# One Trainium2 kernel: GpSimd's arithmetic moved to VectorE and to accumulating DMAs, LoRA weights loaded from tile 28 on

## The chip, the cores and the metric

The kernel runs on the 8 cores of one Trainium2 chip. Each core takes 4 of the 32 batches and all of the weights, and the cores exchange nothing. The metric is device time in microseconds of the slowest core. A core has TensorE (PE in the profile; PEld is its weight load), VectorE (DVE), ScalarE (ACT), GpSimd (POOL) and SyncE (SP), which here only issues DMAs.

## The reference, cut to what is computed

Per batch `b` of 32, with `x[b]` of 128 x 2048, all in float32:

```
att   = softmax(MLP(cond_128))                 # 8 numbers per batch
y[b]  = (sum_k att[b,k] weight[k]) @ x[b] + (att @ bias_k)[b]      # 128x128 @ 128x2048, bias per row
base  = y @ W_base.T + b_base                  # 2048 -> 2048
w     = sparsemax(y @ W_router.T + b_router)   # 8 experts
h     = y @ lora_A                             # 8 experts x rank 16 = 128 columns
out   = x + base + sum_e (h_e * w_e) @ lora_B_e
```

The kernel computes `x @ W` first and mixes the 128 rows afterwards, so that a bias per row of `y` becomes (bias of the row) x (column sum of `W`). It therefore needs the column sums of all weights.

## The kernel before, in words

The weight columns are laid side by side: 136 for LoRA's A and the router, then 2048 for the base, 2184 in all. They are cut in 5 blocks of 438 or 436 columns (`BLOCKS`, `WIDTH`, `LAST` = 4), and each block in 16 chunks of 128 contraction rows (`CHUNKS`), which makes 80 weight tiles, numbered `g` = 0 to 79. For every tile:

- SP loads it into one of 6 raw buffers (`load_w`, L222; it waits until tile `g - 6` has been split and summed),
- ScalarE rounds it (`hi_w`, L307) once TensorE has used the tile 16 places earlier, since `w_hi` and `w_lo` are rings of 16,
- VectorE subtracts to get the low part (`lo_w`, L391, recorded at L384),
- somebody adds it to the column sum: VectorE (`add_w`, L404) for tiles below 32 (`DVE_SUMS` = 2 blocks), GpSimd (L290) from 32 on,
- TensorE does 12 matmuls with it (4 batches x 3 products, `split_product`, L589 to L591), a "chunk".

Each engine runs one fixed list. In loop step `q` ScalarE and VectorE handle tile `q + 16` (`RING`), and TensorE chunk `q`. Block 0 holds the routing columns, and this makes the order around the change:

- TensorE, after chunk 22 (`LOW_AT` = 6 of block 1), multiplies the 136 routing columns; after chunk 26 (`HWT_AT` = 10) it waits for `hw_ready` and makes 4 transposes (L699); after chunks 28, 29, 30 and 31 (`MIX0_AT`) it makes the outputs of block 0 (`output`, L640), which need all of LoRA's B (`x_split`, `NX`) and `hwt_split`.
- VectorE, at `q` = 18, that is after tile 34, runs `route()` (L469 to L511, ends in `hw`). At `q` = 22, after tile 38, it makes `hwt_lo`. At `q` = 23 it runs `add_agg(0)` (L513), at 24 to 27 `finish(0, b)` (L522).
- LoRA's B comes in 4 pieces of 256 KB through the x buffers: SP issues piece `i` behind tile `LORA_AFTER + i`, and ScalarE and VectorE split it behind the same tile (`hi_x`, `lo_x`; the profile calls the low part `b_lo`). `LORA_AFTER` is 34, so VectorE has the first piece's `lo_x(16)` directly ahead of `route()`.
- The residual rows of x (`res`, two buffers) are loaded per block behind tiles 30, 32, 48, 64 and 78 (`RES_AFTER`). The bias row of the base, broadcast to 128 partitions (`bias_bc`, 1 MB, L249), is loaded behind tile 28, and GpSimd adds it to `res` (`add_bias`, L273) 8 tiles behind each residual load. `add_agg(n)` on VectorE waits for that (`res_biased`).

In the last block TensorE goes batch by batch, and the outputs follow one another.

Of the kernel before, what the change touches and what calls it, by code (L numbers as in the profile page):

```python
# [19 lines left out]
DOUT = 2048  # L20
# [38 lines left out]
MIX_FROM = CHUNKS + 1  # L59


DVE_SUMS = 2

LORA_AFTER, BIAS_AFTER = 34, 28
RES_AFTER = [30] + [(n + 1) * CHUNKS for n in range(1, LAST)] + [NW - 2]

BIAS_AT = {RES_AFTER[n] + 8: n for n in range(LAST)}
WARM_UP = 8


# [17 lines left out]
def build(nc, x_t, x_rows, w_tiles, lora_b, b_base, b_router, weight, bias_k, b2, cond_pack, out):  # L88
    with ExitStack() as ctx:
        def sb(name, shape, dt=F32):  # L90
            return ctx.enter_context(nc.sbuf_tensor(name, shape, dt))

        def sem(name):
            return ctx.enter_context(nc.semaphore(name))
# [17 lines left out]
        x_raw = sb("x_raw", [P, XRAW, TOK])  # L112
        w_raw = sb("w_raw", [P, WRAW, WMAX])
        res = sb("res", [P, 2, BATCH, WMAX])
        bias_bc = sb("bias_bc", [P, DOUT])
        wsum = sb("wsum", [P, 2, WMAX])
        wsum_bc = sb("wsum_bc", [P, 2, WMAX])
        kern = sb("kern", [P, KERN, CH])
# [47 lines left out]
        agg_added = sem("agg_added")  # L166
        final_done = sem("final_done")
        res_in = [sem(f"res_in{s}") for s in range(2)]
        res_biased = sem("res_biased")
        stored = [sem(f"stored{s}") for s in range(2)]  # L170
        bias_in = sem("bias_in")
        pack_in = sem("pack_in")
        small_in = sem("small_in")
        kern_in = sem("kern_in")
# [22 lines left out]
        def sums_after(g):  # L197

            return g // CHUNKS * (CHUNKS - 1) + max(g % CHUNKS, 1)
# [14 lines left out]
        @block.sync  # L214
        def _(sp):
            def load_x(i):
                if i >= XRAW:
                    sp.wait_ge(x_split, i - XRAW + 1)
                src = x_t[i, :, :] if i < CHUNKS else lora_b[:, (i - CHUNKS) * BANK:(i - CHUNKS + 1) * BANK]
                sp.dma_start(x_item(i)[0], src).then_inc(x_raw_in[i % XRAW], 16)  # L220

            def load_w(g):  # L222
                if g >= WRAW:
                    sp.wait_ge(w_split, g - WRAW + 1)
                    sp.wait_ge(wsum_added, sums_after(g - WRAW))
                sp.dma_start(w_item(g)[0], w_tiles[g // CHUNKS][g % CHUNKS, :, :]).then_inc(w_raw_in[g % WRAW], 16)  # L226

            def load_res(n):
                if n >= 2:
                    sp.wait_ge(stored[n % 2], n // 2 * BATCH * 16)  # L230
                sp.dma_start(res[:, n % 2, :, 0:NOUT[n]],
                             x_rows[:, :, BASE[n]:BASE[n] + NOUT[n]].rearrange("b p n -> p b n")).then_inc(res_in[n % 2], 16)

            for g in range(NW):
                if g < CHUNKS:
                    load_x(g)
                load_w(g)
                if g == 1:
                    sp.dma_start(pack[:, :], cond_pack).then_inc(pack_in, 16)
                if g == 3:  # L240
                    sp.dma_start(b2_bc[:, :], b2.partition_broadcast(BATCH)).then_inc(small_in, 16)
                    sp.dma_start(bk[:, :], bias_k).then_inc(small_in, 16)
                    sp.dma_start(brt_bc[:, :], b_router.partition_broadcast(P)).then_inc(small_in, 16)
                if g == 8:
                    sp.dma_start(kern[:, :, :], weight).then_inc(kern_in, 16)
                if LORA_AFTER <= g < LORA_AFTER + LORA_PIECES:
                    load_x(CHUNKS + g - LORA_AFTER)
                if g == BIAS_AFTER:
                    sp.dma_start(bias_bc[:, :], b_base.partition_broadcast(P)).then_inc(bias_in, 16)  # L249
                if g in RES_AFTER:  # L250
                    load_res(RES_AFTER.index(g))

            for n in (LAST - 1, LAST):
                for b in range(BATCH):
                    for i, (c0, c1) in enumerate(pieces(n, b)):
                        sp.wait_ge(final_done, nth(n, b) + i)
                        sp.dma_start(out[b, :, BASE[n] + c0:BASE[n] + c1], res[:, n % 2, b, c0:c1]).then_inc(stored[n % 2], 16)
            for s in range(2):
                stores = sum(len(pieces(n, b)) for n in range(s, BLOCKS, 2) for b in range(BATCH))
                sp.wait_ge(stored[s], stores * 16)  # L260


        @block.gpsimd
        def _(pool):
            nc.gpsimd.memset(ident[:, :], 0.0).then_inc(zeroed, 1)
            pool.wait_ge(zeroed, 1)
            nc.gpsimd.affine_select(out=ident[:, :], in_=ident[:, :], compare_op=ALU.not_equal, fill=1.0,
                                    base=0, pattern=[[-1, P]], channel_multiplier=1).then_inc(consts, 1)
            nc.gpsimd.memset(ranked[:, :, :, :], 0.0).then_inc(consts, 1)
            for e in range(EXP):  # L270
                nc.gpsimd.memset(inv_k[:, e:e + 1], 1.0 / (e + 1)).then_inc(consts, 1)

            def add_bias(n):  # L273
                if n == 0:
                    pool.wait_ge(bias_in, 16)
                pool.wait_ge(res_in[n % 2], (n // 2 + 1) * 16)
                for b in range(BATCH):
                    rows = res[:, n % 2, b, 0:NOUT[n]]
                    nc.gpsimd.tensor_tensor(out=rows, in0=rows, in1=bias_bc[:, BASE[n]:BASE[n] + NOUT[n]], op=ALU.add)\  # L279
                      .then_inc(res_biased, 1)  # L280

            for g in range(DVE_SUMS * CHUNKS, NW):
                n, c = g // CHUNKS, g % CHUNKS
                pool.wait_ge(w_raw_in[g % WRAW], (g // WRAW + 1) * 16)
                if c >= 1:
                    total = wsum[:, n % 2, 0:WIDTH[n]]
                    if c == 1:
                        pool.wait_ge(wsum_split, n - 1)
                    pool.wait_ge(wsum_added, n * (CHUNKS - 1) + c - 1)
                    nc.gpsimd.tensor_tensor(out=total, in0=w_item(g - 1)[0] if c == 1 else total, in1=w_item(g)[0],  # L290
                                            op=ALU.add).then_inc(wsum_added, 1)
                if g in BIAS_AT:
                    add_bias(BIAS_AT[g])
            add_bias(LAST)


        @block.scalar
# [84 lines left out]
        def _(dve):  # L382
# [13 lines left out]
            def add_w(g):  # L396

                n, c = g // CHUNKS, g % CHUNKS
                if c == 0 or n >= DVE_SUMS:
                    return  # L400
                total = wsum[:, n % 2, 0:WIDTH[n]]
                if c >= 2:
                    dve.wait_ge(wsum_added, sums_after(g - 1))
                nc.vector.tensor_tensor(out=total, in0=w_item(g - 1)[0] if c == 1 else total, in1=w_item(g)[0], op=ALU.add)\  # L404
                  .then_inc(wsum_added, 1)

# [105 lines left out]

            def add_agg(n):  # L513

                dve.wait_ge(res_biased, nth(n, BATCH - 1))
                dve.wait_ge(wsum_ready, n + 1)
                for b in range(BATCH):
                    rows = res[:, n % 2, b, 0:NOUT[n]]
# [256 lines left out]
```

## Time and profile before

| | us |
|---|---|
| time, median of 3 runs | 248.77 (248.47 to 249.23) |
| span of the profiled execution, slowest core (core 0) | 246.0 |
| spans of the 8 cores | 240.4 to 246.0 |
| PE busy / PEld busy | 228.6 / 212.8 |
| DVE busy | 150.4 |
| ACT busy | 75.2 |
| POOL busy | 74.8 |
| DMA, mean | 136 GB/s |

A row of a timeline names start, duration, engine, line, operation, what is written from what, and in brackets the idle time before it with what released it. Matmuls are pipelined: each is recorded as 0.36 us, while the next starts 0.20 us after it, so the pace is read from the starts. The median time lies 2.8 us above the profiled span, which holds only what lies between the first and the last instruction.

### The profile page before, as it was taken

What the parts mean: (1) busy time and instruction counts of PE and PEld (TensorE: products, weight loads), DVE (VectorE), ACT (ScalarE), POOL (GpSimd) and SP (SyncE); (2) the same over time, 40 slices, a digit from 0 to 9 for tenths busy, and PEclk for the clock granted to TensorE, in tenths of its full rate; (3) what the DMA queues carried; (4) which work ended last, traced back from release to release, by engine and by line L of the source; (5) the groups of instructions that cost most, each with busy time, mean ns of one, the idle gap of its engine ahead of it and who ended that gap; (6) DMA issues with size and microseconds to landing.
All of it is one profiled execution on the core that took longest, in us unless ns stands there. A gap on an engine that the chain in (4) does not pass through costs nothing.

```text
span 245.9 us, 3168 instructions; the slowest of 8 cores (240.4 to 246.0 us)
## 1 busy us (share of the span) xinstructions
PE 228.6 (93%) x1125; PEld 212.8 (87%) x1125; DVE 150.4 (61%) x265; ACT 75.2 (31%) x140; POOL 74.8 (30%) x80
## 2 busy tenths in 40 slices
PE   7999999999992659999999999999999999999991
PEld 5898989999991549999999999999999999999980
DVE  3588899999969999483957437833334652400002
ACT  4493965351144322140313225111313401000000
POOL 1000000000058995300899834285455000000000
PEclk9999999999999597999999999999999999999997
DMA  6989985468993123428664563345450011100001
GB/s 163 272 237 288 306 253 154 111 196 235 261 276 133 36 73 98 113 75 297 174 195 118 139 208 78 83 134 144 86 208 0 0 73 73 39 0 36 3 36 36
DMA packets 20679, 33.45 MB, mean 136 GB/s; under 512 B 2224, under 2 KB 17848, under 8 KB 20536
## 3 DMA queue, kind: packets, MB, share of 16 engines
q1 hardware_dynamic: 18936, 30.84, 43.4%
q10 hardware_dynamic: 1728, 2.41, 2.7%
q8 instruction: 9, 0.15, 0.3%
q14 instruction: 6, 0.05, 0.1%
HBM read 29.05 MB, written 4.19 MB: 135 GB/s over the span
## 4 chain that ended last, share of the span: by engine, by line
PE 60%; DVE 22%; DMA 9%; ACT 3%; issue 2%; SPq 1%; DVEq 0%
PE ps L589 20%; PE ps L591 20%; PE ps L590 20%; DVE w_lo L384 6%; DVE wsum L404 4%; DMA x_raw<-in_lora_b 3%; DMA x_raw<-in_x_t 3%; DVE mix L460 3%; DMA w_raw<-in_w_tiles 3%; DVE x_lo L384 2%; DVE b_lo L384 1%; DVE wts L506 1%; DVE u_lo L384 1%; ACT x_hi L300 1%; SPq L226 1%
## 5 line engine op out<-in xcount | busy, mean ns | idle before, releaser
L589 PE MATMUL ps<-w_hi,x_hi 128*128 128x436 f32 (+1 forms) x316 | 116.2, 368 | 0.3 <-DVE w_lo L384 0.3
L590 PE MATMUL ps<-w_lo,x_hi 128*128 128x436 f32 (+1 forms) x316 | 114.9, 364 | 0.0
L591 PE MATMUL ps<-w_hi,x_lo 128*128 128x436 f32 (+1 forms) x316 | 114.9, 364 | 0.0
L384 DVE TENSOR_TENSOR w_lo<-w_raw,w_hi 128x436 fp32r<-128x436 f32 (+1 forms) x80 | 64.1, 807 | 44.6 <-ACT w_hi L300 44.5
L300 ACT ACTIVATE w_hi<-w_raw 128x436 fp32r<-128x436 f32 (+1 forms) x80 | 45.3, 570 | 101.7 <-PE ps L591 62.3
L589 PEld LDWEIGHTS ps<-w_hi,x_hi 128*128 128x128 f32 x316 | 60.3, 191 | 4.0 <-DVE w_lo L384 0.5
L591 PEld LDWEIGHTS ps<-w_hi,x_lo 128*128 128x128 f32 x316 | 60.2, 191 | 3.6
L590 PEld LDWEIGHTS ps<-w_lo,x_hi 128*128 128x128 f32 x316 | 60.4, 191 | 3.3
L290 POOL TENSOR_TENSOR wsum<-wsum,w_raw 128x436 f32<-128x436 f32 x42 | 48.5, 1155 | 27.5 <-DMA w_raw<-in_w_tiles 25.2
L290 POOL TENSOR_TENSOR wsum<-w_raw 128x436 f32<-128x436 f32 x3 | 2.9, 960 | 85.1 <-DMA w_raw<-in_w_tiles 85.1
L528 DVE TENSOR_TENSOR res<-ps,res 128x436 f32<-128x436 f32 (+3 forms) x21 | 11.6, 558 | 21.3 <-PE ps L591 20.8
L279 POOL TENSOR_TENSOR res<-res,bias_bc 128x436 f32<-128x436 f32 (+2 forms) x20 | 22.6, 1159 | 0.0
L300 ACT ACTIVATE u_hi<-ps 128x436 fp32r<-128x436 f32 (+1 forms) x20 | 9.4, 536 | 43.2 <-PE ps L591 41.5
L384 DVE TENSOR_TENSOR u_lo<-ps,u_hi 128x436 fp32r<-128x436 f32 (+1 forms) x20 | 11.1, 606 | 15.9 <-ACT u_hi L300 15.9
L404 DVE TENSOR_TENSOR wsum<-wsum,w_raw 128x438 f32<-128x438 f32 x28 | 17.0, 607 | 0.0
L384 DVE TENSOR_TENSOR x_lo<-x_raw,x_hi 128x512 fp32r<-128x512 f32 x16 | 11.0, 684 | 6.5 <-ACT x_hi L300 6.4
L519 DVE SCALAR_TENSOR_TENSOR res<-wsum_bc,mixb,res 128x436 f32<-128x436 f32 (+2 forms) x20 | 13.1, 718 | 1.1 <-ACT wsum_bc L300 1.1
L300 ACT ACTIVATE x_hi<-x_raw 128x512 fp32r<-128x512 f32 x16 | 10.1, 631 | 8.8 <-DMA x_raw<-in_x_t 8.6
L589 PE MATMUL ps<-u_hi,mix_hi 128*128 128x436 f32 (+3 forms) x23 | 7.7, 337 | 3.0 <-issue 3.0
L460 DVE SCALAR_TENSOR_TENSOR mix<-kern,att_bc,mix 128x128 f32<-128x128 f32 x28 | 8.0, 351 | 0.0
L591 PE MATMUL ps<-u_hi,mix_lo 128*128 128x436 f32 (+3 forms) x23 | 7.8, 338 | 0.0
L699 PE MATMUL ps<-ident,hw 128*128 128x128 f32 x4 | 1.1, 435 | 7.2 <-DVE hw L508 7.2
(86 smaller groups left out, 118.2 us busy)
## 6 DMA issues: line engine op xcount, KB each, us to landing
w_raw<-in_w_tiles SPq DMA_DIRECT2D x48, 218.0 KB, 3.2
w_raw<-in_w_tiles SPq DMA_DIRECT2D x32, 219.0 KB, 5.0
x_raw<-in_x_t SPq DMA_DIRECT2D x16, 256.0 KB, 5.9
res<-in_x_rows SPq DMA_DIRECT2D x3, 872.0 KB, 6.0
out<-res SPq DMA_DIRECT2D x7, 218.0 KB, 2.4
bias_bc<-in_b_base SPq DMA_DIRECT2D x1, 1024.0 KB, 6.5
x_raw<-in_lora_b SPq DMA_DIRECT2D x4, 256.0 KB, 7.6
res<-in_x_rows SPq DMA_DIRECT2D x1, 876.0 KB, 8.2
```

The lines of the kernel that those rows point to most:

```text
L226: sp.dma_start(w_item(g)[0], w_tiles[g // CHUNKS][g % CHUNKS, :, :]).then_inc(w_raw_in[g % WRAW], 16)
L279: nc.gpsimd.tensor_tensor(out=rows, in0=rows, in1=bias_bc[:, BASE[n]:BASE[n] + NOUT[n]], op=ALU.add)\
L290: nc.gpsimd.tensor_tensor(out=total, in0=w_item(g - 1)[0] if c == 1 else total, in1=w_item(g)[0], op=ALU.add).then_inc(wsum_added, 1)
L300: return nc.scalar.activation(dst, src, ACT.Copy)
L384: return nc.vector.tensor_tensor(out=out, in0=a, in1=hi.bitcast(F32), op=ALU.subtract)
L404: nc.vector.tensor_tensor(out=total, in0=w_item(g - 1)[0] if c == 1 else total, in1=w_item(g)[0], op=ALU.add)\
L460: nc.vector.scalar_tensor_tensor(out=mix[:, b, :], in0=kern[:, k, :], scalar=coef, in1=mix[:, b, :], op0=ALU.mult, op1=ALU.add).then_inc(m ...
L519: nc.vector.scalar_tensor_tensor(out=rows, in0=wsum_bc[:, n % 2, LEAD[n]:WIDTH[n]], scalar=mixb[:, b:b + 1], in1=rows, op0=ALU.mult, op1=A ...
L528: nc.vector.tensor_tensor(out=rows, in0=ps[:, bank_set, b, LEAD[n] + c0:LEAD[n] + c1], in1=rows, op=ALU.add)\
L589: mm(dst, a_hi, m_hi, start=start, stop=False)
L590: mm(dst, a_hi, m_lo, start=False, stop=False)
L591: return mm(dst, a_lo, m_hi, start=False, stop=stop)
```

## The change

Four edits. VectorE's `add_w` sums the tiles of all five blocks; where it starts a block's sum it waits for the split of the sum two blocks back, as GpSimd did. GpSimd's loop over tiles, `add_bias` and the broadcast bias load go away; in their place GpSimd issues, per block, two DMAs that read the block's columns of `b_base` from HBM, broadcast over 128 partitions and 2 batches, and add them to `res` on the way in (`accum_op`), 10 DMAs in all, each pair behind the landing of its residual load. `add_agg` waits for their semaphores. And LoRA's pieces are loaded and split behind tiles 28 to 31 instead of 34 to 37.

```diff
-DVE_SUMS = 2
-
-LORA_AFTER, BIAS_AFTER = 34, 28
+LORA_AFTER = 28
 RES_AFTER = [30] + [(n + 1) * CHUNKS for n in range(1, LAST)] + [NW - 2]
-BIAS_AT = {RES_AFTER[n] + 8: n for n in range(LAST)}
...
-        bias_bc = sb("bias_bc", [P, DOUT])
...
-        res_biased = sem("res_biased")
+        res_biased = [sem(f"res_biased{s}") for s in range(2)]
...
-                if g == BIAS_AFTER:
-                    sp.dma_start(bias_bc[:, :], b_base.partition_broadcast(P)).then_inc(bias_in, 16)
...
-            def add_bias(n):
-                if n == 0:
-                    pool.wait_ge(bias_in, 16)
+            for n in range(BLOCKS):
                 pool.wait_ge(res_in[n % 2], (n // 2 + 1) * 16)
-                for b in range(BATCH):
-                    rows = res[:, n % 2, b, 0:NOUT[n]]
-                    nc.gpsimd.tensor_tensor(out=rows, in0=rows, in1=bias_bc[:, BASE[n]:BASE[n] + NOUT[n]], op=ALU.add)\
-                      .then_inc(res_biased, 1)
-
-            for g in range(DVE_SUMS * CHUNKS, NW):
-                n, c = g // CHUNKS, g % CHUNKS
-                pool.wait_ge(w_raw_in[g % WRAW], (g // WRAW + 1) * 16)
-                if c >= 1:
-                    total = wsum[:, n % 2, 0:WIDTH[n]]
-                    if c == 1:
-                        pool.wait_ge(wsum_split, n - 1)
-                    pool.wait_ge(wsum_added, n * (CHUNKS - 1) + c - 1)
-                    nc.gpsimd.tensor_tensor(out=total, in0=w_item(g - 1)[0] if c == 1 else total, in1=w_item(g)[0],
-                                            op=ALU.add).then_inc(wsum_added, 1)
-                if g in BIAS_AT:
-                    add_bias(BIAS_AT[g])
-            add_bias(LAST)
+                cols = b_base[BASE[n]:BASE[n] + NOUT[n]]
+                for b in range(0, BATCH, 2):
+                    pool.dma_start(res[:, n % 2, b:b + 2, 0:NOUT[n]],
+                                   cols.unsqueeze(0).unsqueeze(0).broadcast_to([P, 2, NOUT[n]]),
+                                   accum_op=ALU.add).then_inc(res_biased[n % 2], 16)
...
-                if c == 0 or n >= DVE_SUMS:
+                if c == 0:
                     return
                 total = wsum[:, n % 2, 0:WIDTH[n]]
                 if c >= 2:
                     dve.wait_ge(wsum_added, sums_after(g - 1))
+                elif n >= 2:
+                    dve.wait_ge(wsum_split, n - 1)
...
-                dve.wait_ge(res_biased, nth(n, BATCH - 1))
+                dve.wait_ge(res_biased[n % 2], (n // 2 + 1) * BATCH // 2 * 16)
```

## Rows read from the trace of the kernel before

**Rows 1.** Spans of the cores: the shortest, with the mean granted TensorE clock.
```profile
core 6: 240.4 us, clock 0.994
```

**Rows 2.** Waits, core 0: engine, line, awaited; us in total, times, longest.
```profile
PE ps L699 <- DVE hw L508: 7.0, 1, 7.0
PE ps L589 <- issue: 2.6, 1, 2.6
```

**Rows 3.** Windows of core 0: stretch, busy us (count) per engine, clock, DMA share, GB/s.
```profile
80.00:90.00 10.00, 7.53 (x28) 6.70 (x28) 9.96 (x9) 3.42 (x9) 9.86 (x9) 0.66 0.16 45
```

**Rows 4.** Timeline of PE, core 0.
```profile
75.11 0.36 PE L591 MATMUL ps<-w_hi,x_lo 128*128 128x438 f32 x1
82.47 1.12 PE L699 MATMUL ps<-ident,hw 128*128 128x128 f32 x4 [7.01 <-DVE hw L508]
...
97.47 0.30 PE L589 MATMUL ps<-u_hi,mix_hi 128*128 128x302 f32 x1
...
98.30 0.37 PE L589 MATMUL ps<-w_hi,x_hi 128*128 128x438 f32 x1
...
100.70 0.36 PE L625 MATMUL ps<-wsum_hi,ones_r 128*128 128x438 f32 x1
```

**Rows 5.** Timeline of DVE, core 0.
```profile
62.27 0.61 DVE L384 TENSOR_TENSOR w_lo<-w_raw,w_hi 128x438 fp32r<-128x438 f32 x1
...
66.47 0.61 DVE L384 TENSOR_TENSOR w_lo<-w_raw,w_hi 128x436 fp32r<-128x436 f32 x1
...
72.38 0.69 DVE L384 TENSOR_TENSOR b_lo<-x_raw,b_hi 128x512 fp32r<-128x512 f32 x1 [1.44 <-ACT b_hi L300]
72.99 1.15 DVE L483 SCALAR_TENSOR_TENSOR low<-wsum_bc,mixb,ps 128x136 f32<-128x136 f32 x4
...
82.34 1.52 DVE L384 TENSOR_TENSOR w_lo<-w_raw,w_hi 128x436 fp32r<-128x436 f32 x1
...
92.23 0.87 DVE L384 TENSOR_TENSOR hwt_lo<-ps,hwt_hi 128x128 fp32r<-128x128 f32 x4
...
93.54 1.85 DVE L519 SCALAR_TENSOR_TENSOR res<-wsum_bc,mixb,res 128x302 f32<-128x302 f32 x4
```

**Rows 6.** The chain that ended last, core 0: start, us, what.
```profile
63.85 7.84 DMA x_raw<-in_lora_b
```

**Rows 7.** Timeline of ACT, core 0: the rounding of tile 34.
```profile
69.31 0.57 ACT L300 ACTIVATE w_hi<-w_raw 128x436 fp32r<-128x436 f32 x1 [0.89 <-DMA w_raw<-in_w_tiles]
```

**Rows 8.** Timeline of SP, core 0: block 0's residual, tiles 31 and 32, tiles 33 and 34.
```profile
55.33 0.43 SPq L231 DMA_DIRECT2D res<-in_x_rows  x1
58.24 1.38 SPq L226 DMA_DIRECT2D w_raw<-in_w_tiles  x2
...
62.42 1.38 SPq L226 DMA_DIRECT2D w_raw<-in_w_tiles  x2
```

**Rows 9.** Timeline of DVE, core 6: the steps of `route()`.
```profile
71.67 1.15 DVE L483 SCALAR_TENSOR_TENSOR low<-wsum_bc,mixb,ps 128x136 f32<-128x136 f32 x4
...
73.49 1.08 DVE L496 TENSOR_TENSOR ranked<-ranked 128x32 f32<-128x32 f32 x2
74.61 0.19 DVE L496 TENSOR_TENSOR taus<-ranked 128x32 f32<-128x32 f32 x1
...
75.95 1.44 DVE L508 TENSOR_TENSOR hw<-low,wts 128x512 f32<-128x512 f32 x1
```

**Rows 10.** Timeline of PE, core 6: the transposes.
```profile
77.44 0.66 PE L699 MATMUL ps<-ident,hw 128*128 128x128 f32 x4 [1.51 <-DVE hw L508]
```

**Rows 11.** DMA issues, core 0, 50 to 72 us: KB each, median us to landing.
```profile
bias_bc<-in_b_base SPq DMA_DIRECT2D x1, 1024.0 KB, 8.0
...
res<-in_x_rows SPq DMA_DIRECT2D x1, 604.0 KB, 7.5
```

**Rows 12.** Windows of core 0, all engines: columns as in rows 3.
```profile
62.00:76.00 14.00, 13.46 (x73) 12.49 (x72) 10.53 (x24) 5.53 (x10) 4.71 (x5) 1.00 0.95 266
```

**Rows 13.** Windows of core 0, VectorE alone: stretch, busy us (count), clock, DMA share, GB/s.
```profile
110.00:190.00 80.00, 38.77 (x53) 1.00 0.51 143
```

More of the change, by code:

```diff
@@ L168, in build @@
         res_in = [sem(f"res_in{s}") for s in range(2)]
-        res_biased = sem("res_biased")
+        res_biased = [sem(f"res_biased{s}") for s in range(2)]
         stored = [sem(f"stored{s}") for s in range(2)]
-        bias_in = sem("bias_in")
         pack_in = sem("pack_in")
```

## The prediction, made before the changed kernel was run

> **What bounds the kernel now.** Start with the busy times and slices of the page (table above): PE is busy for 93% of the span, so only stretches where it isn't can be won. The slices show three: the first one (loading), the last one (the end of the last batch), and one hole at 75 to 98 us, in which the granted clock falls too. The change touches nothing ahead of 51 us and nothing in the end, so the hole is the subject. The waits say who is late there: PE stands 7.0 us before the transposes of L699 for `hw`, the last product of `route()`, and 2.6 us more before the first output of block 0 [rows 2]. The waits give "issue" for the second, but what that output needs and has not is `hwt_lo`, which VectorE starts only at 92.23 [rows 5]. Behind the idle PE also runs at half its clock for a while: the mean grant from 80 to 90 us is 0.66 [rows 3], 1.2 GHz in part of it instead of 2.4.
>
> What the hole costs in all: PE issues its last matmul of chunk 26 at 75.11 and could go on at 75.3. It begins chunk 30 at 98.30 [rows 4], 23.0 us later. The work between is 4 transposes, chunks 27, 28 and 29 and two outputs. At full clock a chunk takes 100.70 - 98.30 = 2.40 us and an output 98.30 - 97.47 = 0.83 [rows 4]; the transposes, without a half clock, at most 0.66 [rows 10]. That is 0.66 + 3 x 2.40 + 2 x 0.83 = 9.5 us. So 13.5 us are lost, and no more can be won here: 7.0 and 2.6 in the two idles, and 3.9 in spells at half clock, some 1.9 behind each idle (3.9 is 13.5 less the two). The shortest core agrees: the same hole is smaller on it (1.5 us ahead of the transposes [rows 10]) and it ends at 240.4 with a clock of 0.994 [rows 1]. So the cores differ mostly by the hole.
>
> Why `hw` is late, from the timeline of VectorE and the chain of waits: `route()` begins at 72.99, directly after `b_lo`, whose wait before it is 1.44 us [rows 5], and the chain goes through the first LoRA piece, issued at 63.85 and landed 7.84 us later [rows 6]. `route()` then takes until the next `w_lo` at 82.34 [rows 5], 9.4 us, because GpSimd is at work at the same time: VectorE's subtraction of a tile, 0.61 us recorded when GpSimd is idle, takes 1.52 beside it [rows 5], and in the window from 80 to 90 GpSimd is busy 9.86 of 10 us and VectorE 9.96 [rows 3].
>
> **The change part by part.**
>
> **LoRA pieces from tile 28 on, sums on VectorE.** I rebuild VectorE's list from tile 28, whose `w_lo` starts at 62.27. From there to the `w_lo` of tile 32 at 66.47 lie four tiles, each with subtraction and sum, 4.20 us in all [rows 5], so 0.525 us per instruction. New in this list are four `b_lo` at 72.99 - 72.38 = 0.61 us [rows 5], 2.44 in all, and the sums of tiles 33 and 34; tile 32 starts its block and has none. `route()` then starts at 62.27 + 4.20 + 2.44 + 0.525 (tile 32) + 4 x 0.525 (tiles 33, 34) = 71.5, with no wait for a LoRA piece: the first is needed at about 63.3, and SP issues it behind tile 28, where the bias load stood, ahead of the residual load behind tile 30 at 55.33 [rows 8]. The fourth goes out behind tile 31, issued at 58.24 [rows 8], so near 58.7, and is needed near 67.8 (62.27 + 4 x 1.05 + 3 x 0.61, less ScalarE's half a microsecond): 9.1 us for what took 7.84 [rows 6].
>
> **`route()` without GpSimd's arithmetic.** Core 6 shows most steps undisturbed: from its start at 71.67 to the first of the three additions at 73.49 is 1.82; each of these takes 0.2 (0.19 recorded for `taus`); from `taus` at 74.61 to the product at 75.95 is 1.34 [rows 9]. The product is 128 x 512, which I price at the 0.61 of a `b_lo`. Sum 1.82 + 2 x 0.2 + 1.34 + 0.61 = 4.2 instead of 9.4. `hw` is ready at 71.5 + 4.2 = 75.7, and PE wants it at 75.3.
>
> **Behind it.** PE: transposes to 76.4, chunks 27 and 28 to 81.2, where it wants `hwt_lo`. VectorE after 75.7: tiles 35 to 38 at 1.05 us, so `hwt_lo` starts at 79.9, and all four are done (0.87 [rows 5]) at 80.8. The second idle is gone, by 0.4 us even for the last batch. Chunk 30 begins at 76.4 + 3 x 2.40 + 2 x 0.83 = 85.2. Next in line is the column sum of block 1, which PE spreads after chunk 30 (at 87.6) if `finish(0, 0)` has freed its bank: VectorE does tile 39 (1.05), `add_agg(0)` (1.85 [rows 5]), tile 40 (1.05), `wsum_lo` (0.53) and `finish(0, 0)` (0.4), to 80.8 + 4.9 = 85.7. So 1.9 us are to spare. From 85.2 on PE has what it had from 98.30 on: 13.1 us won.
>
> **The other 43 sums**, about 0.525 us each, cost nothing, since PE hides them: from 110 to 190 us VectorE is busy 38.8 of 80 us [rows 13]. A chunk takes 2.40 us and brings one more sum, so 80 / 2.40 x 0.525 = 17.5 us come on top, 56 of 80. Where a block ends, one sum stands ahead of `lo_u`, 0.5 us, against 4.8 us until PE's next output.
>
> **The bias load** (1 MB, 8.0 us to landing [rows 11]) goes away; the LoRA pieces (1 MB) take its place in time. No SP queue gets longer: behind tiles 34 to 37 four issues go away.
>
> **The 10 accumulating DMAs** have no like in this trace. Block 0's pair waits for a residual load issued at 55.3 that takes 7.5 us [rows 8, 11], so it starts near 63. Each moves 2 x 128 x 302 x 4 bytes = 309 KB. From below: free, if landed before VectorE reaches `add_agg(0)` at 81.9, or by 83.8, which uses up the slack. From above: the pair moves as many bytes as the residual load; if each DMA takes as long as that whole load, 7.5 us, and they go one after the other, the bias is in at 78. Hidden either way. The later pairs have tens of microseconds. What they cost others is the question. From 62 to 76 us the DMA engines are 95% busy at 266 GB/s [rows 12]; tile 34 was issued near 63.4, and its rounding (0.57) began at 69.31 [rows 7, 8]; the new list wants its `w_lo` at 71.5 - 1.05 = 70.5, so the rounding begun by 69.9, and the tile may come 0.6 us later than before. If the pair goes ahead of it in part, it comes later still: at 266 GB/s the pair's 0.62 MB are 2.3 us if its bytes count once. Against that, the bias load is out of the engines' way. Between 0 and 2.3 us I take 1.0. VectorE has nothing to put in this time, so PE stands 1.0 us longer; core 6 kept its clock over an idle of 1.5 us [rows 1, 10], so I add none for the clock.
>
> The Trainium skill ("Collectives: The Full Stack", section on the bandwidth ceiling) says that an adding transfer is slower because it reads two sources. By that, as an estimate, the 2.3 us would be 4.6. No row here shows an accumulating DMA.
>
> **The sum.** 246.0 - 13.1 + 1.0 = 233.9 us of span. The median of the runs lies 2.8 us above the span: 236.7 us. Its own range: 234.5 (delay of `route()` nil, and a shorter start on the slowest core) to 239 (delay of 3.3 us).
>
> **The rivals.**
>
> *The tile loads are held up more.* For it: the engines are nearly full where the pairs for blocks 0 and 1 start [rows 12], and the second is bigger. If each byte of the pair takes the engines twice, 4.6 us, and all of it goes ahead of tile 34, that tile is 4.6 us late less the 0.6, so PE idles 4.4 us including the 0.4 above. The clock takes 1.9 more. Span 232.9 + 4.0 + 1.9 = 238.8, time 241.6. Against it: less backlog without the broadcast load.
>
> *The bias of block 0 comes only when VectorE pauses.* GpSimd must make the descriptors itself, and VectorE is busy without a break from 62 to 81.9. If it can't meanwhile, VectorE reaches `add_agg(0)`, stands, and the pair starts then: 81.9 + 8.0 (the bias load's time [rows 11]) = 89.9, 6.1 us beyond the 83.8 from which it counts, plus 1.9 for the clock: 232.9 + 8.0 + 2.8 = 243.7. Against it: VectorE's instructions here are each half a microsecond, with a semaphore between many. The Trainium skill ("SBUF — State Buffer", "Who interferes with whom") says that VectorE's 2-port modes, which copies and `tensor_scalar` can enter, lock GpSimd out, and that descriptor generation starves; it holds that subtractions of two tensors don't do this, and those are nearly all there is here. No run here shows it.
>
> *Slower: the accumulation itself is slow.* Two DMAs that add element by element in SBUF, in one queue. VectorE stands at `add_agg(0)`, and behind it in its list all further tiles, then PE at the spread of the sum after chunk 30. It counts from 83.8 and cancels the 13.1 won, less the clock's 1.9, when the pair lands at about 95, so when each DMA takes 16 us from 63 on. At 20 each the pair lands at 103: 232.9 + 19.2 + 1.9 + 2.8 = 256.8. Against it: 16 us for 309 KB is 19 GB/s, a fourteenth of the rate of [rows 12].
>
> *The change doesn't do what it says*: the LoRA piece isn't what `route()` waits for, and the sums on VectorE eat the rest. Then 248.8. Against it: the rebuilt list, with the sums in it, and the 7.84 us in the chain [rows 6].
>
> **How the numbers follow.** Forecast 0.66, tile loads held up 0.17, bias late 0.07, slow accumulation 0.07, no effect 0.03. Predicted 236.7 us. The range from 234.0 to 243.0 takes in the forecast and the first rival, and leaves 0.17 out: the bias that is late and slower forms of it, the slow accumulation, no effect. A measurement of this kernel tells 0.3% from no change: faster 0.90, within 0.3% 0.03, slower 0.07.
>
> **What the changed kernel's profile would show.** Right: `b_lo` four times at 0.6 us before `route()`; `route()` starting near 72 and lasting 4.2 us; a wait of PE at L699 under 2 us and none before the first output; a clock of 1.00 from 80 to 100; chunk 30 starting near 86; VectorE busy about 56 of 80 us later on. Wrong: a wait of `w_hi` for its tile just ahead of `route()` of over 3 us (first rival); a wait of VectorE at L519 of block 0 for a DMA (second and third rival, told apart by when the pair starts); new holes of PE after 110 us (accumulating DMAs delaying tiles throughout). The forecast would also fail if GpSimd's DMAs add time at the start or the end, which this trace can't tell.

## The result and the profile after

| | before | after |
|---|---|---|
| median of the runs, same chip | 249.0 us (248.47 to 250.3) | 245.63 us (244.97 to 246.09) |
| ratio, 95% interval | | 0.9852 [0.9814, 0.989] |
| span of the slowest core | 246.0 us | 243.6 us |
| forecast | | 236.7 us, range 234.0 to 243.0 |

The kernel got faster, as forecast, but by 1.5% instead of 4.9%, and the time lies 2.6 us outside the range. Some executions of a program on all cores fall into a slower state whatever the kernel, and the medians and ratios in this document are of the others. The spans of the cores (microseconds from first to last instruction, then the mean granted clock) are the first thing to read:

```profile
core 0: 243.6 us, clock 0.982
core 1: 235.9 us, clock 0.991
core 2: 236.2 us, clock 0.992
core 3: 242.0 us, clock 0.978
...
```

Cores 1 and 2 (and 4, 236.6) came within 3 us of the forecast span of 233.9; core 6 missed it by 3.9, and cores 0, 3, 5 and 7 (241.6 to 243.6) by 8 to 10. Which cores are the bad ones changes from run to run, so it is nothing in the data. The slices of the page (core 0, 6.1 us a slice) show how little of the hole has closed there:

```profile
PE   5999999999994299999999999999999999999991
...
PEclk9999999999999679999999999999999999999998
DMA  6989997468996798539999677855464711100011
GB/s 154 298 251 297 289 238 158 117 130 154 276 182 146 152 177 186 162 83 270 156 253 210 167 177 139 108 189 131 101 210 73 75 73 73 39 0 37 3 37 37
```

One hole is left, at 73 to 85 us. PE's waits on core 0, against [rows 2]:

```profile
PE ps L679 <- DVE hw L488: 7.5, 1, 7.5
...
PE ps L569 <- DVE u_lo L362: 0.5, 1, 0.5
```

The wait ahead of the transposes is as long as before (7.0), the one before the first output is gone, and a new one of 0.5 us stands before an output of block 1. VectorE's timeline of core 0 (start, duration, then the instruction and the idle ahead of it) says who is late, against [rows 5]:

```profile
68.80 0.69 DVE L362 TENSOR_TENSOR b_lo<-x_raw,b_hi 128x512 fp32r<-128x512 f32 x1 [0.63 <-ACT b_hi L278]
69.54 0.61 DVE L362 TENSOR_TENSOR w_lo<-w_raw,w_hi 128x436 fp32r<-128x436 f32 x1
77.16 0.61 DVE L362 TENSOR_TENSOR w_lo<-w_raw,w_hi 128x436 fp32r<-128x436 f32 x1 [7.00 <-ACT w_hi L278]
77.69 0.61 DVE L384 TENSOR_TENSOR wsum<-w_raw 128x436 f32<-128x436 f32 x1
78.21 0.60 DVE L362 TENSOR_TENSOR w_lo<-w_raw,w_hi 128x436 fp32r<-128x436 f32 x1
78.74 0.60 DVE L384 TENSOR_TENSOR wsum<-wsum,w_raw 128x436 f32<-128x436 f32 x1
79.26 1.15 DVE L463 SCALAR_TENSOR_TENSOR low<-wsum_bc,mixb,ps 128x136 f32<-128x136 f32 x4
...
82.87 0.69 DVE L488 TENSOR_TENSOR hw<-low,wts 128x512 f32<-128x512 f32 x1
83.48 0.61 DVE L362 TENSOR_TENSOR w_lo<-w_raw,w_hi 128x436 fp32r<-128x436 f32 x1
```

The LoRA pieces are in on time but for the last, which costs 0.63 us. `route()` runs from 79.26 to the next `w_lo` at 83.48, 4.2 us instead of 9.4. But the subtraction of tile 33 stands 7.00 us for ScalarE, and ScalarE, and in the chain the whole core, for that tile's load (ScalarE's timeline, then the chain of core 0):

```profile
76.56 2.66 ACT L278 ACTIVATE w_hi<-w_raw 128x436 fp32r<-128x436 f32 x5 [7.05 <-DMA w_raw<-in_w_tiles]
```
```profile
62.24 14.30 DMA w_raw<-in_w_tiles
76.56 0.58 ACT w_hi L278
```

14.30 us for 218 KB; in the kernel before, tile 33 landed in 5.3 to 6.4 us on all eight cores, in the changed one in 6.9 to 14.3. On core 1 tile 33's subtraction waits 0.67 us, `route()` starts at 73.13, PE waits 1.4 us: the forecast's picture. The engines carry the difference (windows of core 0: width, busy times, granted clock, share of the DMA engines, GB/s):

```profile
60.00:65.00 5.00, 5.00 (x26) 4.69 (x26) 5.00 (x11) 2.12 (x4) 0.68 (x1) 1.00 1.07 318
65.00:70.00 5.00, 5.00 (x32) 4.80 (x32) 4.32 (x8) 1.42 (x3) 0.66 (x1) 1.00 0.98 211
70.00:75.00 5.00, 5.00 (x27) 4.74 (x26) 0.16 (x1) 0.00 (x0) 0.00 (x0) 1.00 1.02 150
80.00:90.00 10.00, 6.38 (x24) 5.97 (x25) 9.69 (x33) 3.17 (x9) 1.21 (x1) 0.66 0.84 149
```

From 70 to 75 us the DMA engines are as full as at 60 to 65, and move half the bytes. What was issued ahead of tile 33 (62.24) is as many bytes as before, but not at the same time: the bias load went out whole at 51.13 in the kernel before (first line), and the LoRA pieces in its place go out from 50.95 to 58.44 (SP of core 0, first and last piece). The residual loads of blocks 0 and 1 stand where they stood.

```profile
51.13 0.44 SPq L249 DMA_DIRECT2D bias_bc<-in_b_base  x1
```
```profile
50.95 0.43 SPq L215 DMA_DIRECT2D x_raw<-in_lora_b  x1
...
58.44 0.64 SPq L215 DMA_DIRECT2D x_raw<-in_lora_b  x1
```

GpSimd's timeline shows the accumulating DMAs one by one, though the program has no wait between those of a pair; the page's queues give their price:

```profile
64.32 1.34 POOL L270 DMA_DIRECT2D res<-in_b_base  x1 [62.39 <-DMA res<-in_x_rows]
76.79 1.23 POOL L270 DMA_DIRECT2D res<-in_b_base  x1 [11.13 <-issue]
```
```profile
q1 hardware_dynamic: 18792, 29.79, 45.2%
q0 software_dynamic: 2720, 4.19, 15.2%
...
res<-in_b_base POOLq DMA_DIRECT2D x6, 436.0 KB, 7.6
...
res<-in_x_rows SPq DMA_DIRECT2D x1, 876.0 KB, 14.3
```

SP's queue: 45.2% for 29.79 MB, 1.52% a MB; the accumulating queue: 15.2 / 4.19 = 3.63% a MB, 2.4 times as much (with distinct rows, run 9, it is still 1.8 times as much: 11.8% for 4.19 MB against 47.4% for 29.79). Two suspects, then: these DMAs, and the residual load of block 1 (876 KB behind tile 32), which took 14.3 us (7.6 in the kernel before) and shares the engines with tile 33.

### The profile page after: what moved, and what is told of

It is laid out like the page before. It is cut to its first block, busy times and chain, and to the rows that moved or that the text cites. A ratio compares the mean times of both kernels' runs of the same rounds, so it can differ in the third digit from the quotient of the medians.

```text
span 243.6 us, 3108 instructions; the slowest of 8 cores (235.9 to 243.6 us)
## 1 busy us (share of the span) xinstructions
PE 227.2 (93%) x1125; PEld 211.9 (87%) x1125; DVE 148.0 (61%) x310; ACT 75.0 (31%) x140; POOL 13.5 (6%) x25
## 3 DMA queue, kind: packets, MB, share of 16 engines
q1 hardware_dynamic: 18792, 29.79, 45.2%
q0 software_dynamic: 2720, 4.19, 15.2%
HBM read 32.19 MB, written 4.19 MB: 149 GB/s over the span
## 4 chain that ended last, share of the span: by engine, by line
PE 61%; DVE 20%; DMA 12%; ACT 2%; SPq 1%; issue 1%; DVEq 0%
PE ps L569 20%; PE ps L571 20%; PE ps L570 20%; DMA w_raw<-in_w_tiles 9%; DVE w_lo L362 6%; DVE wsum L384 5%; DMA x_raw<-in_x_t 3%; DVE mix L440 3%; DVE x_lo L362 2%; DVE u_lo L362 1%; ACT w_hi L278 1%; ACT L319 1%; SPq L221 1%; SPq L215 1%; ACT x_hi L278 0%
## 5 line engine op out<-in xcount | busy, mean ns | idle before, releaser
L278 ACT ACTIVATE w_hi<-w_raw 128x436 fp32r<-128x436 f32 (+1 forms) x80 | 45.2, 570 | 103.5 <-PE ps L571 61.6
L362 DVE TENSOR_TENSOR w_lo<-w_raw,w_hi 128x436 fp32r<-128x436 f32 (+1 forms) x80 | 48.6, 608 | 45.1 <-ACT w_hi L278 44.9
L384 DVE TENSOR_TENSOR wsum<-wsum,w_raw 128x436 f32<-128x436 f32 (+1 forms) x70 | 42.4, 605 | 0.0
L270 POOL DMA_DIRECT2D res<-in_b_base x10 | 12.3, 1232 | 174.2 <-DMA res<-in_x_rows 132.1
L278 ACT ACTIVATE x_hi<-x_raw 128x512 fp32r<-128x512 f32 x16 | 10.1, 629 | 7.7 <-DMA x_raw<-in_x_t 7.5
L499 DVE SCALAR_TENSOR_TENSOR res<-wsum_bc,mixb,res 128x436 f32<-128x436 f32 (+2 forms) x20 | 11.5, 639 | 1.1 <-ACT wsum_bc L278 1.1
L570 PE MATMUL ps<-u_lo,mix_hi 128*128 128x436 f32 (+3 forms) x23 | 7.7, 335 | 0.0
L679 PEld LDWEIGHTS ps<-ident,hw 128*128 128x128 f32 x4 | 0.7, 218 | 7.9 <-DVE hw L488 7.9
## 6 DMA issues: line engine op xcount, KB each, us to landing
res<-in_x_rows SPq DMA_DIRECT2D x1, 876.0 KB, 14.3
```

The lines of the kernel that those rows point to most:

```text
L270: pool.dma_start(res[:, n % 2, b:b + 2, 0:NOUT[n]], cols.unsqueeze(0).unsqueeze(0).broadcast_to([P, 2, NOUT[n]]), accum_op=ALU.add).then_i ...
L278: return nc.scalar.activation(dst, src, ACT.Copy)
L362: return nc.vector.tensor_tensor(out=out, in0=a, in1=hi.bitcast(F32), op=ALU.subtract)
L499: nc.vector.scalar_tensor_tensor(out=rows, in0=wsum_bc[:, n % 2, LEAD[n]:WIDTH[n]], scalar=mixb[:, b:b + 1], in1=rows, op0=ALU.mult, op1=A ...
L570: mm(dst, a_hi, m_lo, start=False, stop=False)
```

## The experiments

All are the changed kernel with one edit, unless said otherwise. "Landing" is from issue to arrival. Runs 1 to 4, 5 to 8 and 9 to 11 were made on three chips, on which the kernel before took 249.4 to 250.1 us, so small differences are better read from the ratios to it. A run without the bias, or with a wrong one, shows a time and is no usable kernel.

**1. The accumulating DMAs left out** (the bias isn't added). Edit: the loop over the blocks in GpSimd's program goes, and

```diff
-                dve.wait_ge(res_biased[n % 2], (n // 2 + 1) * BATCH // 2 * 16)
+                dve.wait_ge(res_in[n % 2], (n // 2 + 1) * 16)
```


> The changed kernel without its 10 accumulating DMAs: the bias of the base isn't added, and add_agg waits for the residual load alone. Theory T (the accumulating DMAs hold up tile 33, which landed 14.3 us after its issue on core 0 of the changed kernel): tile 33 lands in 5 to 6 us as before the change, route() starts near 72, PE waits under 1.5 us at the transposes on every core, and the time is 235 to 238 us. Rival R (the LoRA pieces and the residual load of block 1, now all ahead of tile 33 in SP's queue, hold it up by themselves): tile 33 still takes over 10 us on the slow cores and the time stays at 243 to 246.

Measured 242.93 us, ratio 0.972 [0.9658, 0.9782]: 2.7 us under the changed kernel (3.3 by the ratios), not the 9 that are missing, and between T and R. Tile 33 lands in 6.4 to 10.3 us. On core 2 it is in time, and there the rebuild of the prediction can be read as it stands: `route()` at 70.43 (71.5 with the rebuild), no wait of PE for `hw`, span 233.4 (232.9). On core 4 `route()` starts at 75.75 and PE waits 5.0. So the DMAs are a part of the cause only.

**2. The LoRA pieces back to tile 34.**

```diff
-LORA_AFTER = 28
+LORA_AFTER = 34
```


> The changed kernel with the LoRA pieces back behind tiles 34 to 37; sums on VectorE and accumulating DMAs stay. T: with 1 MB less ahead of tile 33 that tile comes sooner (8 to 10 us), but the first LoRA piece, issued behind tile 34 into engines that also run the accumulating pair, lands near 75 or later and route() waits for it: 245 to 250 us. R: tile 33 lands in 5 to 6 us; the LoRA piece in 8, so route() starts near 73 and, with GpSimd quiet, lasts 4.2: hw at 77, 238 to 240 us.

245.89 us, ratio 0.9854 [0.9741, 0.9967], as the changed kernel. Tile 33 lands in 9.3 to 10.5 us on every core, without LoRA pieces ahead of it, and PE waits 4.2 to 6.1 us for `hw`: each core is hit, none as badly as core 0 above.

**3. Only the LoRA pieces at 28, in the kernel before** (GpSimd's arithmetic and the broadcast load stay).

```diff
-LORA_AFTER, BIAS_AFTER = 34, 28
+LORA_AFTER, BIAS_AFTER = 28, 28
```


> The kernel before with one part of the change alone: LoRA pieces behind tiles 28 to 31; GpSimd still sums and adds the bias, whose load stays behind tile 28. T: route() no longer waits for the piece but still runs beside GpSimd (some 8 to 9 us): it ends near 80 to 81 instead of 82.4, and the three b_lo behind it (1.4 us each) are gone, so the second idle of PE goes: 242 to 245 us. R: LoRA, bias load and residual loads together delay tile 33 past 74 us as in the changed kernel: 248 or more.

251.3 us, ratio 1.0044 [1.0008, 1.0081]: 0.4% slower than the kernel before, so R and not T. Tile 33 lands in 8.4 to 14.2 us, `route()` starts at 72.5 to 80.3 and takes 9.0 us beside GpSimd's arithmetic, PE waits 5.8 to 12.8. Core 0's chain:

```profile
63.20 14.20 DMA w_raw<-in_w_tiles
77.42 0.58 ACT w_hi L300
```

The same 14.2 us, without any accumulating DMA: another megabyte ahead of tile 33 is enough for that. This run has both the bias load and the LoRA pieces there; the changed kernel has the LoRA pieces, and the accumulating pair in the place of the bias load.

**4. The residual loads of blocks 0 and 1 apart from the LoRA pieces.**

```diff
-RES_AFTER = [30] + [(n + 1) * CHUNKS for n in range(1, LAST)] + [NW - 2]
+RES_AFTER = [24, 38] + [(n + 1) * CHUNKS for n in range(2, LAST)] + [NW - 2]
```


> The changed kernel with the residual loads of blocks 0 and 1 behind tiles 24 and 38 instead of 30 and 32, and so the first two accumulating pairs near 46 to 62 us and from 77 us on. T: no accumulating DMA and no big residual load lies between 60 and 75 us, tile 33 lands in under 6 us, route() starts near 72, PE waits under 1.5 us: 235 to 238 us. R (VectorE's list itself or the LoRA pieces are the cause): no better than 243.

244.66 us, ratio 0.9777 [0.9702, 0.9851], where T gave 235 to 238; tile 33 still lands in 7.7 to 10.4 us on seven cores. But now the first pair runs at 50 to 60 us, alone with tiles and LoRA pieces, and can be seen (windows of core 3, columns as above; queues and landings of 44 to 68 us on the same core):

```profile
52.00:56.00 4.00, 4.00 (x22) 3.79 (x21) 4.00 (x13) 1.72 (x4) 0.00 (x0) 1.00 0.97 40
56.00:60.00 4.00, 4.00 (x21) 3.77 (x21) 3.93 (x10) 0.00 (x0) 0.00 (x0) 1.00 1.02 70
```
```profile
q1 hardware_dynamic: 2297, 3.54, 57.0%
q0 software_dynamic: 384, 0.44, 36.6%
...
res<-in_b_base POOLq DMA_DIRECT2D x2, 302.0 KB, 11.5
```

Full engines, 40 to 70 GB/s. The pair takes 36.6% of the engines for 0.44 MB. This left two explanations. A: adding in SBUF is slow. H: the source is slow, since all 128 partitions (and both batches) read the same row of `b_base`, 1208 bytes, from the same place in HBM.

**5 and 6. Adding and source told apart.** Both on top of run 4. In 5 the DMAs still add, but distinct rows of x (so a wrong bias); in 6 they read the broadcast row, but only copy it into a spare tile, each after the one before it (no bias).

```diff
-                                   cols.unsqueeze(0).unsqueeze(0).broadcast_to([P, 2, NOUT[n]]),
+                                   x_rows[b:b + 2, :, BASE[n]:BASE[n] + NOUT[n]].rearrange("b p n -> p b n"),
```
```diff
-                    pool.dma_start(res[:, n % 2, b:b + 2, 0:NOUT[n]],
-                                   cols.unsqueeze(0).unsqueeze(0).broadcast_to([P, 2, NOUT[n]]),
-                                   accum_op=ALU.add).then_inc(res_biased[n % 2], 16)
...
+                    pool.dma_start(spare[:, :, 0:NOUT[n]],
+                                   cols.unsqueeze(0).unsqueeze(0).broadcast_to([P, 2, NOUT[n]])).then_inc(res_biased[n % 2], 16)
```


> res24_38 with one thing changed: the 10 accumulating DMAs read the block's rows of x in HBM, different for every partition and core, instead of the one bias row broadcast (so x is added twice and the bias never). Same bytes, same adding, same queue. Theory A (adding is what makes these DMAs slow): the first DMA of block 0 still takes about 10 us, and the engines still move only 40 to 70 GB/s from 52 to 60 us. Theory H (the many reads of one short row, by 8 cores at once, make them slow): each lands in under 6 us, the engines move over 150 GB/s in that stretch, tile 33 comes in under 6 us and the time falls to 237 to 239 us.

> res24_38 with the 10 DMAs of GpSimd kept in queue, source, size and place, but as plain copies of the broadcast bias row into a spare tile instead of additions to res (the bias isn't added; each waits for the one before, as the trace shows the accumulating ones do). Theory A: a plain copy of 309 KB lands in 3 to 5 us, and the time falls to 237 to 239 us. Theory H: it takes about 10 us as the accumulating one does, and the time stays at 243 to 246 us.

Distinct rows, added: 239.65 us, ratio 0.9615 [0.9547, 0.9683], tile 33 in 2.6 to 3.8 us. Broadcast, copied: 244.82 us, ratio 0.9823 [0.9722, 0.9923], tile 33 in 4.0 to 10.5. Both are medians of two executions. The same two views of core 3 (windows, then queue and landing of 44 to 68 us), of the adding kernel

```profile
52.00:56.00 4.00, 4.00 (x22) 3.79 (x21) 4.00 (x13) 1.46 (x4) 0.92 (x1) 1.00 1.03 206
```
```profile
q0 software_dynamic: 544, 0.62, 19.3%
...
res<-in_x_rows POOLq DMA_DIRECT2D x2, 302.0 KB, 6.8
```

and of the copying one:

```profile
52.00:56.00 4.00, 4.00 (x23) 3.81 (x22) 3.93 (x11) 0.00 (x0) 0.00 (x0) 1.00 0.85 113
```
```profile
q0 software_dynamic: 159, 0.62, 38.6%
...
spare<-in_b_base POOLq DMA_DIRECT2D x2, 302.0 KB, 10.8
```

A window of 4 us on one core says little of the rate (56 to 60 us shows 242 GB/s in the copying kernel), so take all eight cores. From the first issue of block 0's pair to the second landing it is 16.8 to 23.8 us where one row is added (run 4), 15.7 to 21.8 where it is copied, and 13.5 to 14.8 where rows of x are added. The pair's packets keep the 16 engines busy for 13.9, 12.9 and 7.4 us per MB in the mean of the cores; on single cores one row costs 6.8 to 18.4, so on some it is hardly dearer than distinct rows.

The source decides the time: 5 us lie between one row and distinct rows, and adding or copying the one row makes no difference that these runs can tell. H holds as the cause, A falls. One thing stays open: 7.4 us per MB is still about twice the 3.3 to 4.9 of SP's loads beside it. A plain copy of distinct rows by GpSimd was not run, so whether that factor is the adding, the queue or the smaller packets (1137 bytes in the mean, against some 1650) is not shown.

**7. Both suspects away:** run 1 and run 4 in one (no bias).


> res24_38 without the accumulating DMAs (the bias isn't added). Theory (two loads hold up tile 33: the accumulating DMAs and the residual load of block 1 ahead of it in SP's queue): with both gone tile 33 lands in under 6 us on all cores, PE waits under 1 us at the transposes on all of them, and the time is 235 to 238 us, 5 to 8 under no_bias (242.9). Rival (the four LoRA pieces alone crowd the stretch from 51 to 62 us): tile 33 takes over 8 us on some cores and the time is 241 to 243.

239.75 us, ratio 0.9599 [0.9531, 0.9668]; tile 33 in 2.4 to 3.2 us on all cores, PE waits at most 1.0 us for `hw`. The LoRA pieces are still at 28, so these alone are not the trouble. The time lies 1.8 us above the expected range although the hole is closed; that part is in the end of the kernel (last section), and the same holds for runs 5 and 8.

**8. The bias by GpSimd again, all loads apart** (complete). LoRA pieces behind tile 26, bias load behind 40, residual loads behind 30 and 38; GpSimd adds the bias to the finished rows in blocks 0 to 2 and to the residual in 3 and 4; the column sums stay on VectorE.

```diff
-LORA_AFTER = 28
+LORA_AFTER, BIAS_AFTER = 26, 40
...
+                if g == BIAS_AFTER:
+                    sp.dma_start(bias_bc[:, :], b_base.partition_broadcast(P)).then_inc(bias_in, 16)
...
```


> A version meant to beat both, complete: sums on VectorE and early LoRA pieces (behind tiles 26 to 29) as in the change, no accumulating DMA; the 1 MB bias load moved behind tile 40 and the residual load of block 1 behind tile 38, so that neither lies ahead of tile 34; GpSimd adds the bias with its own arithmetic, for blocks 0 to 2 to the finished rows just before their stores, for blocks 3 and 4 to the residual as before. If the traffic ahead of tile 34 and GpSimd's arithmetic beside route() are the whole cause, PE waits under 1 us at the transposes on all cores and the time is 235 to 238 us. If GpSimd's reads beside VectorE still cost on the path to hwt_lo or later, 239 to 243.

238.98 us, ratio 0.9593 [0.9522, 0.9664]. Tile 33 in 2.4 to 2.6 us, `route()` takes 4.2 us and PE waits at most 1.0. The time falls on the edge of the second range, but its reason doesn't show: the last matmuls start at 228.0 to 230.1 us, as in run 7, and what is longer is the end. So twenty additions on GpSimd cost nothing that shows when they lie outside of `route()`.

**9, 10 and 11. The broadcast source alone, and with the loads apart** (all complete). The host lays `b_base` out as 128 equal rows; partition p reads row p, and all else stays. 9 is the changed kernel with it, 10 has the residual loads of run 4 too, 11 is 10 with four times the memory for GpSimd's descriptors.

```diff
-                cols = b_base[BASE[n]:BASE[n] + NOUT[n]]
+                cols = b_base[:, BASE[n]:BASE[n] + NOUT[n]]
...
-                                   cols.unsqueeze(0).unsqueeze(0).broadcast_to([P, 2, NOUT[n]]),
+                                   cols.unsqueeze(1).broadcast_to([P, 2, NOUT[n]]),
...
-        "b_base": a["L0_ffn_b_base"],
+        "b_base": np.tile(a["L0_ffn_b_base"], (P, 1)),
```
```diff
-    nc = bacc.Bacc("TRN2", target_bir_lowering=False, num_devices=CORES, dynamic_dma_scratch_size=1024)
+    nc = bacc.Bacc("TRN2", target_bir_lowering=False, num_devices=CORES, dynamic_dma_scratch_size=4096)
```


> The changed kernel, complete, with one thing altered: the host lays out b_base as 128 equal rows, and each accumulating DMA reads row p for partition p instead of one row for all 128. Same bytes, same order, same adding. Theory H (the repeated reading of one short row of HBM is what makes these DMAs slow, and it holds up the tile loads): median 241 to 243.5 us, as with the bias left out (242.9), 2 to 4 us under the changed kernel's 245.6; landing of a 302 KB member near 7 us; tile 33 to landing 6 to 10 us in the median of the cores, the rest being the residual load of block 1 behind tile 30. Theory A (adding in SBUF is the costly part, beside the row): 244.5 to 246.

> As the run before, with the residual loads of blocks 0 and 1 behind tiles 24 and 38. Complete. Theory H: both causes are gone, so 239 to 240.5 us, as without the bias (239.75) and as with the rows of x as source (239.65); tile 33 lands in 2.5 to 5.5 us, PE waits under 1.5 us for hw. Theory A: at or above 241.5 us, since the adding stays.

> As the run before, with the memory for the descriptors of GpSimd's DMAs four times as large (4096 instead of 1024 bytes a partition). Complete. Theory (GpSimd's DMAs stand one behind the other because there is room for one of them at a time): the gap between the two issues of a pair falls from 5.5 to 7 us to under 3 us, and the time stays within 0.5% of the run before, since nobody waits for the bias. Rival (they stand for another reason, as the making of descriptors itself): the gap stays at 5.5 to 7 us.

Run 9: 244.58 us, ratio 0.9834 [0.9768, 0.9901]. H gave 241 to 243.5: missed, and the time lies in the range of A; what rules A out is run 10, which adds as much. The DMAs did get cheaper (queue 11.8% for 4.19 MB instead of 15.2%; 7.2 us at the median instead of 7.6), but tile 33 still lands in 8.0 to 12.7 us, and the residual load of block 1 in 13.9. Run 10: 238.91 us, ratio 0.9586 [0.9532, 0.964], with run 8 the fastest kernel here, tile 33 in 2.6 to 5.7 us. Run 11: 239.59 us, ratio 0.9608 [0.9544, 0.9672]. The queues of core 3 in run 10, 44 to 68 us, to be held against those of runs 4 to 6:

```profile
q1 hardware_dynamic: 2810, 4.33, 65.1%
q0 software_dynamic: 544, 0.62, 18.1%
```

GpSimd's timeline of core 3, of run 10

```profile
49.37 1.34 POOL L270 DMA_DIRECT2D res<-in_b_base  x1 [47.44 <-DMA res<-in_x_rows]
55.03 1.23 POOL L270 DMA_DIRECT2D res<-in_b_base  x1 [4.32 <-issue]
```

and of run 11:

```profile
48.65 2.58 POOL L270 DMA_DIRECT2D res<-in_b_base  x2 [46.72 <-DMA res<-in_x_rows]
```

So it was room for descriptors that held the second of a pair until the first was through (in the changed kernel the first landed at 76.53 on core 0, and the second went out at 76.79), and it cost nothing: nobody waits for the bias.

**The six kernels side by side**, medians in us and ratios to the kernel before:

| residual loads behind tiles | one row of `b_base` | distinct rows | no accumulating DMAs |
|---|---|---|---|
| 30 and 32 | 245.6, 0.985 (the change) | 244.6, 0.983 | 242.9, 0.972 |
| 24 and 38 | 244.7, 0.978 | 238.9, 0.959 | 239.75, 0.960 |

By the ratios the distinct rows alone are worth 0.4 us and the loads apart alone 1.9, with intervals that overlap that of the change; both are worth 6.6, clear of it. With the loads apart, the accumulating DMAs cost nothing that shows from distinct rows and some 5 us from one row. With the loads together tile 33 is late whatever they read: from the issue of tile 28 near 50.6 us to that of tile 33 at 62.24 (core 0), SP asks for 6 x 218 + 4 x 256 + 604 + 876 = 3812 KB, some 335 GB/s, where the most that the windows above show is 318. That sum is not all of it: the kernel before asks for as many bytes in the same stretch, the bias load in place of the four pieces, and its tile 33 lands in 5.3 to 6.4 us.

## Why the prediction was wrong, and where it was right

**Right.** What `route()` waited for, and how long it takes without GpSimd (4.2 us, and 4.2 measured). The second idle went, with `hwt_lo` directly behind (87.66, PE doesn't wait). Chunk 30 near 86: not in the changed kernel (94.97 on core 0), but 86.19 on core 3 of run 10, from where the rest takes 143.4 us to the last matmul, 142.7 before. The sums on VectorE stay hidden but for half a microsecond (below), and cost less than said: 44.5 us busy of 80 from 110 to 190 us, where I had 56, since the other instructions get shorter too without GpSimd (in that window `w_lo` takes 613 ns in the mean, 855 before).

**The step that failed** is the term for what the accumulating DMAs cost others, the wait for a tile just ahead of `route()`: "Between 0 and 2.3 us I take 1.0." On core 0 PE idles 7.1 us more than the rebuild had. Three things in it. First, the pair is priced "if its bytes count once": from one row it takes the engines 1.8 times as long as from distinct rows in the mean of the cores, and 2 to 3 times on core 3 (of 44 to 68 us, 36.6% for 0.44 MB in run 4 and 38.6% for 0.62 MB in run 6, against 18.1% for 0.62 MB in run 10). Second, "the bias load is out of the engines' way", and the LoRA pieces "take its place in time": they are equal in bytes, but the last piece goes out 7 us later than the bias load did, 4 us ahead of tile 33, while I let tile 34 land in the time it had before (0.6 us to spare). Even without the pair (run 1) tile 33 lands in 6.4 to 10.3 us, where it took 5.3 to 6.4 before; that the later issue does this fits the rows, but was not tried by itself. The pair came on top. Run 3 shows what one more megabyte in that stretch does, up to 14.2 us for a tile. Third, I checked tile 34; tile 33, ahead of it in VectorE's list, came late too, and its wait is the one that counted. On core 0 in numbers: PE idles 7.5 us where the rebuild had 0.4 (+7.1); 9 matmuls at half clock, from 84.39 to 87.82, take 3.43 us instead of 1.8 (+1.6); the new wait for `u_lo` (+0.5); PE is ready for the transposes at 76.1, not 75.3 (+0.8); the end (+0.1). 10.1 of the 10.7 us between 232.9 and 243.6.

**A smaller miss:** "one sum stands ahead of `lo_u`, 0.5 us, against 4.8 us". After `finish(0, 3)` four tiles at 1.05 us, each with its sum, lie ahead of `lo_u`; the cover of 4.8 is used up, and PE waits 0.5 us.

**The rivals.** "The tile loads are held up more" is what happened, sign and place (a wait of `w_hi` of over 3 us just ahead of `route()`), with 241.6 us at a chance of 0.17, 4.0 us less than measured. Its worst case was each byte of the pair taking the engines twice, all of it ahead of the tile, PE idle 4.4 us; it was 7.5. The Trainium skill ("Collectives: The Full Stack", section on the bandwidth ceiling) has an adding transfer slower for its two sources; by it the pair was an estimated 4.6 us of the engines. With distinct rows the trace agrees in size (18.1% of 24 us, 4.3 us, in run 10), though no run here separates the adding from the queue. With one row it is twice that, 9.3 us (38.6%, run 6), with no adding at all. As the cause of the lost time runs 5, 6 and 10 don't bear the adding out: adding from distinct rows costs nothing that a run here can tell, copying from one row costs 5 us. The bias late for want of descriptors didn't come: the first DMA was issued at 64.32 while VectorE was busy without a break, and VectorE didn't wait for it. Nor did the slow accumulation.

**Where the last 2 us are.** Even run 10 has 238.9 and not 236.7. Its hole is closed (PE waits at most 0.9 us at the transposes) and its last matmul starts at 228.2 to 229.6 us on all cores; with the 5.0 us from there to the end that the kernel before needs, its slowest core would end at 234.6, where the forecast had 233.9. It ends at 236.8: the end itself has become longer (last section).

## What to carry to other kernels

Where two small loads are moved or a transfer is added, list every byte that is issued in that stretch and divide by the rate the trace shows there; a landing time from before the change holds only if that sum doesn't grow and its bytes aren't asked for later. Ask of each DMA what its source is: here the broadcast of a short row cost some 5 us of the whole, and 128 equal rows in HBM cost nothing that shows. When two causes fill the same resource, curing one can show next to nothing (0.4 us here, of 6.6): cross them before a verdict.

## What the runs showed of the hardware

**One short row read by all partitions.** On core 3 a DMA of 302 KB lands in 6.8 us from distinct rows (mean of the pair) and in 10.8 to 11.5 us from one row, copied or added. Busy time of the engines per MB of the pair, mean of the eight cores: 7.4 and 7.9 us from distinct rows (runs 5 and 10), 12.9 and 13.9 from one row (runs 6 and 4). The longer broadcast of the kernel before (8192 bytes for each partition, [rows 11]) was not tried against it.

**The end and the neighbour.** From the last matmul to the end of the span takes 5.0 to 5.4 us on all eight cores of the kernel before. In 24 pairs of neighbouring cores (0 and 1, 2 and 3, ...) of 13 profiles, whose last matmuls lie 1.9 us or more apart, it is 5.0 to 5.9 us on every core, also on the 17 of these cores that end within 0.3 us of some core that is not the neighbour. In the 28 pairs that lie closer it is 5.2 to 9.1, over 6 on both cores in 20 of them, and 8.8 to 9.1 in the three closest (0.08 to 0.11 us apart). The data of the last two stores has moved by then; it is the landing that is late (share of the DMA engines and GB/s in the last columns; run 8, core 6, then the landing of its last stores, and below it that of core 3):

```profile
231.00:232.00 1.00, 0.00 (x0) 0.00 (x0) 0.15 (x1) 0.00 (x0) 0.00 (x0) 1.00 0.25 77
232.00:233.00 1.00, 0.00 (x0) 0.00 (x0) 0.00 (x0) 0.00 (x0) 0.00 (x0) 1.00 1.26 141
233.00:234.00 1.00, 0.00 (x0) 0.00 (x0) 0.00 (x0) 0.00 (x0) 0.00 (x0) 0.72 0.24 5
```
```profile
out<-res SPq DMA_DIRECT2D x2, 109.0 KB, 6.2
```
```profile
out<-res SPq DMA_DIRECT2D x2, 109.0 KB, 3.3
```

In the kernel before, the neighbours' last matmuls lay 2.4 to 3.1 us apart and none paid; a change that evens out the cores, as runs 7, 8 and 10 do, brings them together and gives up to 4 us back. This is read across profiles: no run sets the distance on purpose, and what the neighbours share at that point stays open.
